# Copies of the identity and mask tiles issued ahead of nine loads on SyncE's queue

## The chip, the cores and the metric

One core of a Trainium2 chip runs the whole program in one launch. The metric is the device time of one execution in microseconds; a figure for a kernel is the median of its runs. TensorE (PE) multiplies matrices into eight banks of accumulators, VectorE (DVE), ScalarE (ACT) and GpSimd (POOL) do the rest, and SyncE (SP) issues every DMA of this kernel from one queue, in the order of the program.

## The reference, cut to what matters

Two transformer layers over an input of 4 x 512 x 256, each an attention and a feed-forward part with a layer norm behind every residual sum:

```python
x = layernorm(x + L0_attn(x))   # 16 heads of 16, causal, biases in the output projection
x = layernorm(x + L0_ffn(x))    # 8 experts, the best 2 of them weighted by a softmax router
x = layernorm(x + L1_attn(x))   # 16 heads of 128, 4 groups of keys and values, causal
x = layernorm(x + L1_ffn(x))    # router with a capacity of 64 per expert, one shared MLP
```

Everything is in 32-bit floats. The kernel reaches that precision with pairs of 16-bit tiles, a high and a low part.

## The kernel before, in words

The 2048 tokens are 16 tiles of 128. The first layer's attention, which the change touches, is a pipeline over slots -6 to 33: slot p works on pair p of heads of the group g = p // 2, and each engine's program is a loop over the slots that does the parts of several groups that are due. There is no scheduler; the order on each engine is that of the code, and engines meet at semaphores.

Before the slots SyncE issues the loads of the first activations (x_t), the projection weights (wqkv) and the constants, then the first two of the 19 weight chunks (512 KB each, into the two halves of `stage`, L359). Then come nine loads that are needed late: `x_tok`, 2 MB, the residual rows, first read by POOL's `add_bias` in slots 27 to 30 (L1835), and eight small ones, biases and router weights, first read by POOL's `small_weights` in slot 18. Behind them, after a wait on `c_ready` (eleven constants made by POOL, the last of them `mask_b` at L1787), stand six moves (L372): the halves of `ident_b`, `future` and `mask_b` are copied to the other 64 partitions, since a matmul that uses half of the array needs its operand there. PE's first scores (`l0_scores`, L515 and L520) wait for all six on `ld_s`.

Then SyncE's own loop over the slots begins: `v_out(g)` writes the values of group g, which DVE has put into `v_tok`, to DRAM (L386), `v_back(g)` reads them back in another layout (L391), `load_chunk` brings the next weight chunk once POOL has split the one before the last, and `load_x` the next activations. There is one `v_tok`: DVE's `l0_values(g)` (L1347) waits until the write of group g - 1 has landed. On DVE the order around that place is: low parts of group 1 (L1307), the key stack of group 0 (`l0_k_stack`, L1339), the values of group 1 (L1347), the low part of the second activation block (L1307, xt_lo), then the row maxima of the first scores (`l0_maxima`, L1365). On PE it is: projection and values of group 1 (L446 to L448), then the first scores, which also wait for the key stack.

Of the kernel before, what the change touches and what calls it, by code (L numbers as in the profile page):

```python
# [11 lines left out]
P = 128  # L12
E = 256
KE = E // P
NB = 4
# [89 lines left out]
Z_ALL = 2  # L105
BIAS_SLOTS = range(27, 31)
SMALL_SLOT = 18
X_SLOTS = {-3: 1, 6: 2, 14: 3}
POOL_HALVES = {slot - 3: half for slot, half in enumerate(
    (n, part) for n in range(NCH) for part in range(2) if part == 1 or n % 2 == 0)}  # L110
# [31 lines left out]
def build(nc, x_tok_d, x_t_d, wqkv_d, wall_d, const_d, bp_d, outb_d, b2_d, rb_d, eb_d, rw0_d, rw1_d, b1_d, out_d):  # L142
    ctx = ExitStack()
    with ctx:
# [198 lines left out]
        @block.sync  # L343
        def _(sp):
            def x_rows(ap, t0, t1):
                return ap.rearrange("p (k t) -> p k t", k=KE)[:, :, t0:t1]

            sp.dma_start(x_rows(xt_f[:, 0, :], 0, P), x_rows(x_t_d[:, 0, :], 0, P)).then_inc(ld_first, 16)
            for k in range(KE):
                sp.dma_start(wqkv_f[:, k * 3 * E:(k + 1) * 3 * E], wqkv_d[:, k * 3 * E:(k + 1) * 3 * E]  # L350
                             ).then_inc(ld_w[k], 16)
            sp.dma_start(consts[:, 0:P], const_d[:, 0:P]).then_inc(ld_i, 16)
            sp.dma_start(x_rows(xt_f[:, 0, :], P, TOK), x_rows(x_t_d[:, 0, :], P, TOK)).then_inc(ld_x[0], 16)
            sp.dma_start(consts[:, P:CONSTS], const_d[:, P:CONSTS]).then_inc(ld_c, 16)
            sp.dma_start(xt_f[:, 1, :], x_t_d[:, 1, :]).then_inc(ld_x[1], 16)

            sp.wait_ge(w_lo_d, KE)
            for cc in range(2):
                sp.dma_start(stage[:, cc * CH:cc * CH + CH], wall_d[:, cc * CH:cc * CH + CH]).then_inc(ld_ch[cc], 16)  # L359
            sp.dma_start(x_tok[:, :].rearrange("p (t e) -> p t e", e=E), x_tok_d).then_inc(ld_xtok, 16)  # L360
            sp.dma_start(bp_bc[:, :], bp_d.partition_broadcast(P)).then_inc(ld_b, 16)
            sp.dma_start(outb_bc[:, :], outb_d.partition_broadcast(P)).then_inc(ld_b, 16)
            sp.dma_start(b2_bc[:, :], b2_d.partition_broadcast(P)).then_inc(ld_b, 16)
            sp.dma_start(rb_bc[:, :], rb_d.partition_broadcast(P)).then_inc(ld_b, 16)
            sp.dma_start(rw_f[:, 0, :], rw0_d).then_inc(ld_b, 16)
            sp.dma_start(rw_f[:, 1, :], rw1_d).then_inc(ld_b, 16)
            sp.dma_start(b1_col[:, :], b1_d).then_inc(ld_b, 16)
            sp.dma_start(eb_f, eb_d).then_inc(ld_b, 16)
            sp.wait_ge(c_ready, C_ALL)
            for src, dst in ((ident_b, ident_s), (future, future_s), (mask_b, mask_s)):  # L370
                for h in range(2):
                    sp.dma_start(dst[ROWS * h:ROWS * (h + 1), :], src[ROWS * (1 - h):ROWS * (2 - h), :]  # L372
                                 ).then_inc(ld_s, 16)

            def load_x(b):
                sp.wait_ge(x_lo_d, x_pieces(b - 1))
                sp.dma_start(xt_f[:, b % 2, :], x_t_d[:, b, :]).then_inc(ld_x[b % 2], 16)

            def load_chunk(cc):
                sp.wait_ge(ch_done, cc - 1)  # L380
                sp.dma_start(stage[:, (cc % 2) * CH:(cc % 2) * CH + CH],
                             wall_d[:, cc * CH:cc * CH + CH]).then_inc(ld_ch[cc % 2], 16)

            def v_out(g):
                sp.wait_ge(a["vt"], g + 1)
                sp.dma_start(v_dram[g * P:(g + 1) * P, :], v_tok).then_inc(v_wr, 16)  # L386

            def v_back(g):
                hold(sp, a["pv"], 3 * (g - 1))
                sp.wait_ge(v_wr, 16 * (g + 1))  # L390
                sp.dma_start(  # L391
                    v_pos[g % 2][:, :, :, 0:D0].rearrange("p u k d -> p (u k) d"),
                    v_dram[g * P:(g + 1) * P, :].rearrange("(n t) (c d) -> (t c) n d", t=8, d=D0)
                ).then_inc(v_ld[g % 2], 16)

            for p in SLOTS:
                g, j = divmod(p, 2)
                for n in range(NCH - 2):
                    if SPLIT_AT[n] == p - 1:
                        load_chunk(n + 2)  # L400
                if j == 1 and 0 <= g + 3 < NT:
                    v_out(g + 3)
                if j == 1 and 0 <= g + 1 < NT:
                    v_back(g + 1)
                if p in (-1, 0):
                    load_x(3 + p)
                if p == BIAS_SLOTS[0]:
                    sp.wait_ge(eb_ready, 1)
                    sp.wait_ge(a["vp"], NT)
                    for q in range(4):  # L410
                        for i in range(3):
                            sp.dma_start(eb3[32 * q + i:32 * q + i + 1, :], eb_p[4 * q:4 * q + 4, i, :]
                                         ).then_inc(eb_moved, 16)


            def l1_turns(u):

                hold(sp, c["pv"], u - 1)
                for src, dst, ready in ((ps_hi, pt_hi, (c["row"], 4 * u + 4)), (ps_lo, pt_lo, (c["tlo"], u + 1))):
                    sp.wait_ge(*ready)  # L420
                    sp.dma_start_transpose(dst[u % 2][:, :].rearrange("p (b q) -> p b q", q=P), src[u % 2]
                                           ).then_inc(l1_turned[u % 2], 16)

            for u in range(NH):
                l1_turns(u)

            sp.wait_ge(c["o"], NT)
            for b in range(NB):
                sp.wait_ge(e["pick"], TT * (b + 1))
                sp.dma_start_transpose(  # L430
                    chosen_t[:, b * TT * TOK:(b + 1) * TT * TOK].rearrange("p (b q) -> p b q", q=P),
                    chosen[:, b * TT * TOK:(b + 1) * TT * TOK]).then_inc(turned_picks[b], 16)

            outputs = [(b * TT, TT) for b in range(NB - 1)] + [(t, 2) for t in range(NT - TT, NT, 2)]
            for t, n in outputs:
                sp.wait_ge(e["x"], t + n)
                sp.dma_start(out_d[:, t:t + n, :],
                             x_tok[:, t * E:(t + n) * E].rearrange("p (t e) -> p t e", e=E)).then_inc(out_done, 16)
            sp.wait_ge(out_done, 16 * len(outputs))
# [1331 lines left out]
        def _(pool):  # L1771
# [58 lines left out]

            def add_bias(b):
                if b == 0:
                    pool.wait_ge(ld_xtok, 16)
                rows = x_tok[:, b * TT * E:(b + 1) * TT * E].rearrange("p (t e) -> p t e", e=E)
                pool.tensor_tensor(rows, rows, bp_bc[:, :].unsqueeze(1).to_broadcast([P, TT, E]), ALU.add  # L1835
                                   ).then_inc(xb_done, 1)
# [191 lines left out]
```

## Time and profile before

| | |
|---|---|
| median of 3 runs | 928.34 us (925.98 to 932.94) |
| profiled execution | 935.09 us |
| its span, first to last instruction | 933.3 us |
| mean granted TensorE clock in it | 0.954 of full speed |
| PE busy | 839.0 us, 90% of the span |
| DVE busy | 698.6 us, 75% |
| all DMA of the span | 67.70 MB, mean 73 GB/s |

Times in a profile row are microseconds from the start of the span. A timeline row gives start, duration, engine, line, operation, what it writes and reads, the count, and in brackets how long the engine idled before it and what released it. SPq is SyncE issuing a DMA; that time is the issue alone, and the data lands later. A half clock is 1.2 GHz on TensorE, full is 2.4 GHz.

### The profile page before, as it was taken

The page shows a single profiled execution, that of the slowest core. Times are in us where ns is not written, and L with a number is a line of the kernel's source. Part 1 is how long each engine was busy: PE and PEld are TensorE (multiplying, and loading weights), DVE is VectorE, ACT ScalarE, POOL GpSimd, SP SyncE. Part 2 cuts the span into 40 slices and gives each one's busy share as a digit, 9 for nine tenths or more (in the row PEclk, how much of TensorE's full clock was granted, in tenths as well). Part 3 has the DMA queues.
Part 4 walks back from the last instruction along what each step waited for, and adds up shares of the span by engine and source line. Part 5 has one row for each costly group of instructions (what it writes and reads, how often), then busy time and mean ns, then how long its engine had stood idle before and what let it go on. Part 6 is the DMA issues. An engine that isn't in the chain of part 4 may idle for free.

```text
span 933.3 us, 22064 instructions
## 1 busy us (share of the span) xinstructions
PE 839.0 (90%) x8221; PEld 519.7 (56%) x8221; DVE 698.6 (75%) x1932; ACT 495.8 (53%) x1176; POOL 391.7 (42%) x735
## 2 busy tenths in 40 slices
PE   5899999997598989879999999999999999994895
PEld 2455555553344444445655776666767766673465
DVE  3677777776667877758989888888888888835536
ACT  3477777764334445337666556555555565522053
POOL 4446565543444745433433333333333333342534
PEclk8899999999788989999999999999999999997798
DMA  7333332320000000005667565656555655520402
GB/s 261 109 93 79 73 79 60 93 31 7 1 1 1 1 1 0 1 1 100 123 115 117 99 112 95 107 97 94 97 97 100 111 94 108 105 53 1 91 1 91
DMA packets 218458, 67.70 MB, mean 73 GB/s; under 512 B 211296, under 2 KB 214384, under 8 KB 218224
## 3 DMA queue, kind: packets, MB, share of 16 engines
q1 hardware_dynamic: 218352, 66.29, 35.8%
q8 instruction: 66, 1.08, 0.5%
q14 instruction: 40, 0.33, 0.1%
HBM read 17.92 MB, written 4.19 MB: 24 GB/s over the span
## 4 chain that ended last, share of the span: by engine, by line
PE 62%; DVE 12%; issue 10%; POOL 7%; DMA 5%; ACT 2%; SPq 1%; POOLq 0%; DVEq 0%; ACTq 0%
PE bank L446 12%; PE bank L447 11%; PE bank L448 11%; DMA att<-w_lo 4%; PE bank L573 4%; PE bank L801 3%; PE bank L803 3%; PE bank L802 3%; DVE nm L1365 3%; PE bank L520 2%; POOL scr L1891 2%; DVE w_lo L1389 2%; PE bank L515 2%; POOL scr L1896 2%; PE bank L496 2%
## 5 line engine op out<-in xcount | busy, mean ns | idle before, releaser
L1103 ACT ACTIVATE att<-att,nm 128x512 f32<-128x512 f32 (+3 forms) x256 | 141.5, 553 | 104.0 <-DVE nm L1378 102.6
L1008 ACT ACTIVATE scr<-bank 128x512 bf16<-128x512 f32 (+3 forms) x210 | 111.5, 550 | 112.6 <-PE bank L803 49.9
L446 PE MATMUL bank<-w_hi,scr 128*128 128x256 bf16 (+1 forms) x480 | 148.1, 309 | 10.7 <-DVE scr L1307 10.0
L447 PE MATMUL bank<-w_lo,scr 128*128 128x256 bf16 (+1 forms) x480 | 148.0, 308 | 0.0
L448 PE MATMUL bank<-w_hi,scr 128*128 128x256 bf16 (+1 forms) x480 | 147.8, 308 | 0.0
L1365 DVE TENSOR_REDUCE nm<-bank 128x1 f32<-128x512 f32 (+3 forms) x256 | 110.6, 484 | 40.1 <-PE bank L520 40.1
L1378 DVE CUSTOM_DVE_ANT_0 att<-bank,consts 128x512 f32<-128x512 f32 (+3 forms) x256 | 113.4, 483 | 15.0 <-PE bank L448 15.0
L1940 POOL TENSOR_SCALAR wqkv_hi<-att,rr 128x512 bf16<-128x512 f32 (+3 forms) x128 | 65.6, 532 | 138.6 <-DVE rr L1395 138.6
L1307 DVE TENSOR_TENSOR scr<-bank,scr 128x256 bf16<-128x256 f32 (+1 forms) x146 | 77.4, 540 | 58.2 <-ACT scr L1008 58.0
L1054 ACT ACTIVATE att<-bank 128x512 f32<-128x512 f32 (+1 forms) x192 | 90.8, 528 | 52.8 <-PE bank L557 52.6
L1940 POOL TENSOR_SCALAR w_hi<-att,rr 128x512 bf16<-128x512 f32 (+3 forms) x128 | 65.6, 532 | 106.5 <-DVE rr L1395 106.5
L801 PE MATMUL bank<-att,w_hi 128*128 128x384 bf16 (+2 forms) x320 | 84.1, 273 | 9.1 <-DMA att<-w_lo 8.5
L802 PE MATMUL bank<-att,w_hi 128*128 128x384 bf16 (+2 forms) x320 | 87.2, 273 | 0.0
L803 PE MATMUL bank<-att,w_lo 128*128 128x384 bf16 (+2 forms) x320 | 83.9, 273 | 0.0
L447 PE MATMUL bank<-w_lo,w_hi 128*128 128x512 bf16 (+3 forms) x256 | 76.6, 299 | 0.0
L446 PE MATMUL bank<-w_hi 128*128 128x512 bf16 (+3 forms) x256 | 73.3, 299 | 0.4 <-DVE w_lo L1307 0.4
L448 PE MATMUL bank<-w_hi,w_lo 128*128 128x512 bf16 (+3 forms) x256 | 73.3, 299 | 0.0
L1135 ACT ACTIVATE scr<-bank 128x512 f32<-128x512 f32 x64 | 38.1, 597 | 64.9 <-PE bank L448 37.2
L1307 DVE TENSOR_TENSOR w_lo<-bank,w_hi 128x512 bf16<-128x512 f32 x96 | 66.4, 692 | 7.2 <-ACT w_hi L1008 6.6
L1008 ACT ACTIVATE w_hi<-bank 128x512 bf16<-128x512 f32 x96 | 55.8, 582 | 25.4 <-PE bank L448 25.2
L446 PE MATMUL bank<-xt_hi,w_hi 128*128 128x512 bf16 x176 | 67.3, 382 | 1.2 <-DVE xt_lo L1307 1.0
L447 PE MATMUL bank<-xt_lo,w_hi 128*128 128x512 bf16 x176 | 67.2, 382 | 0.0
(206 smaller groups left out, 2060.8 us busy)
## 6 DMA issues: line engine op xcount, KB each, us to landing
scr<-wall_in SPq DMA_DIRECT2D x19, 512.0 KB, 4.7
x_tok<-x_tok_in SPq DMA_DIRECT2D x1, 2048.0 KB, 10.5
v_by_token<-scr SPq DMA_DIRECT2D x16, 128.0 KB, 1.8
scr<-v_by_token SPq DMA_DIRECT2D x16, 128.0 KB, 3.3
scr<-x_t_in SPq DMA_DIRECT2D x3, 512.0 KB, 5.9
out<-x_tok SPq DMA_DIRECT2D x3, 512.0 KB, 2.6
scr<-wqkv_in SPq DMA_DIRECT2D x2, 384.0 KB, 3.7
att<-w_hi SPq DMA_TRANSPOSE x32, 3.3
```

The source lines that it names most:

```text
L446: pe.matmul(out, l_hi, r_hi, start=start, stop=False, skip_group_check=check)
L447: pe.matmul(out, l_hi, r_lo, start=False, stop=False, skip_group_check=check)
L448: return pe.matmul(out, l_lo, r_hi, start=False, stop=stop, skip_group_check=check)
L801: pe.matmul(out, v1_hi[:, vs], hi, start=(kt, q0) == (0, 0), stop=False, skip_group_check=True)
L802: pe.matmul(out, v1_hi[:, vs], lo, start=False, stop=False, skip_group_check=True)
L803: last = pe.matmul(out, v1_lo[:, vs], hi, start=False, stop=(kt == TT - 1), skip_group_check=True)
L1008: return act.activation(out, in_, ACT.Copy)
L1103: last = act.activation(at, at, ACT.Exp, bias=nm[:, j % 2, qt:qt + 1], scale=-1.0, accum_out=rs[:, j % 2, qt:qt + 1])
L1307: return dve.tensor_tensor(out, bank_cols, hi, ALU.subtract)
L1365: last = dve.tensor_reduce(nm0[:, p % 2, h, qt:qt + 1], bank[n % 2][:, col:col + w], AX.X, ALU.max)
L1378: last = dve.tensor_tensor_reduce(s_sb[j % 2][:, S_OFF[qt]:S_OFF[qt] + w], bank[turn][:, col:col + w], mask[:, 512 - w:512], -scale, HUGE, ...
L1940: pool.tensor_scalar(ps_hi[j % 2][:, at], s_sb[j % 2][:, at], rr[:, j % 2, qt:qt + 1], 1.0, ALU.mult, ALU.mult).then_inc(c["row"], 1)
```

## The change

The six moves and their wait now stand directly behind the two weight chunks. The nine loads leave that place and go into the loop over the slots: `x_tok` in four pieces of 512 KB in slots 3, 9, 15 and 21, the eight small loads one each in slots 4 to 11, always as the last thing of SyncE's slot. POOL's first `add_bias` waits for four pieces instead of one load. The work of the other engines is the same.

```diff
+ROW_SLOTS = (3, 9, 15, 21)
+SMALL_LOADS = 4
...
-            sp.dma_start(x_tok[:, :].rearrange("p (t e) -> p t e", e=E), x_tok_d).then_inc(ld_xtok, 16)
-            sp.dma_start(bp_bc[:, :], bp_d.partition_broadcast(P)).then_inc(ld_b, 16)
...
-            sp.dma_start(eb_f, eb_d).then_inc(ld_b, 16)
             sp.wait_ge(c_ready, C_ALL)
             for src, dst in ((ident_b, ident_s), (future, future_s), (mask_b, mask_s)):
                 for h in range(2):
                     sp.dma_start(dst[ROWS * h:ROWS * (h + 1), :], src[ROWS * (1 - h):ROWS * (2 - h), :]
                                  ).then_inc(ld_s, 16)
+
+            def load_rows(b):
+                sp.dma_start(x_tok[:, b * TT * E:(b + 1) * TT * E].rearrange("p (t e) -> p t e", e=E),
+                             x_tok_d[:, b * TT:(b + 1) * TT, :]).then_inc(ld_xtok, 16)
...
+            def load_small(i):
+                sp.dma_start(*small[i]).then_inc(ld_b, 16)
...
                 if p in (-1, 0):
                     load_x(3 + p)
+                if p in ROW_SLOTS:
+                    load_rows(ROW_SLOTS.index(p))
+                if p - SMALL_LOADS in range(8):
+                    load_small(p - SMALL_LOADS)
...
                 if b == 0:
-                    pool.wait_ge(ld_xtok, 16)
+                    pool.wait_ge(ld_xtok, 16 * NB)
```

On SyncE, behind the second weight chunk and up to the first write of values, the queue read before:

```order
L359 DMA scr<-wall_in 128x1024
L360 DMA x_tok<-x_tok_in 128x4096
L361 DMA bp_bc<-bp_in 128x256
...
L367 DMA b_col<-b_in 128x8
L368 DMA scr<-eb_in 16x128
L372 DMA scr<-ident_b 64x128 [waits c_ready]
L372 DMA scr<-ident_b 64x128
L372 DMA scr<-scr 64x128 x2
L372 DMA past<-past 64x128 x2
L386 DMA v_by_token<-scr 128x256 [waits l0_vt] x2
```

and reads now:

```order
L361 DMA scr<-wall_in 128x1024
L365 DMA scr<-ident_b 64x128 [waits c_ready]
L365 DMA scr<-ident_b 64x128
L365 DMA scr<-scr 64x128 x2
L365 DMA past<-past 64x128 x2
L390 DMA v_by_token<-scr 128x256 [waits l0_vt] x2
```

The six moves and the write of the values (v_by_token) have nine issues fewer ahead of them. In slots 3 to 5 of the same queue, where scr<-wall_in is a weight chunk and scr<-v_by_token the values read back, it read before:

```order
L386 DMA v_by_token<-scr 128x256 [waits l0_vt]
L391 DMA scr<-v_by_token 128x16x16 [waits v_wr,l0_pv]
L381 DMA scr<-wall_in 128x1024 [waits ch_done]
L386 DMA v_by_token<-scr 128x256 [waits l0_vt]
L391 DMA scr<-v_by_token 128x16x16 [waits v_wr,l0_pv]
```

and reads now:

```order
L390 DMA v_by_token<-scr 128x256 [waits l0_vt]
L395 DMA scr<-v_by_token 128x16x16 [waits v_wr,l0_pv]
L369 DMA x_tok<-x_tok_in 128x1024
L377 DMA bp_bc<-bp_in 128x256
L385 DMA scr<-wall_in 128x1024 [waits ch_done]
L390 DMA v_by_token<-scr 128x256 [waits l0_vt]
L395 DMA scr<-v_by_token 128x16x16 [waits v_wr,l0_pv]
L377 DMA outb_bc<-outb_in 128x256
```

A quarter of x_tok and the first small load stand behind the read of the values of slot 3 and ahead of the next weight chunk.

## Rows read from the trace of the kernel before

**Rows 1.** The page, busy time (share of the span) and count, PE.
```profile
PE 839.0 (90%) x8221; PEld 519.7 (56%) x8221; DVE 698.6 (75%) x1932; ACT 495.8 (53%) x1176; POOL 391.7 (42%) x735
```
**Rows 2.** Timeline of SyncE's queue, 0 to 30 us.
```profile
8.42 0.43 SPq L360 DMA_DIRECT2D x_tok<-x_tok_in  x1
...
14.72 1.22 SPq L372 DMA_DIRECT2D scr<-ident_b  x2
```
**Rows 3.** The chain that ended last, 10 to 60 us: start, us, what.
```profile
17.89 0.60 SPq L372
18.54 3.93 DMA v_by_token<-scr
...
29.59 0.42 PE bank L446
...
41.98 0.22 PE bank L446
...
55.70 1.30 DVE nm L1365 x2
```
**Rows 4.** Timeline of PE, 0 to 60 us.
```profile
6.62 0.38 PE L446 MATMUL bank<-wqkv_hi,xt_hi 128*128 128x512 bf16 x1 [1.82 <-DVE wqkv_lo L1307]
...
16.27 0.27 PE L448 MATMUL bank<-wqkv_hi,xt_lo 128*128 128x256 bf16 x1
22.41 0.26 PE L515 MATMUL bank<-past,ident_b 64*128 64x128 bf16 x1 [5.86 <-DMA past<-past]
```
**Rows 5.** Timeline of DVE, 0 to 60 us.
```profile
16.56 1.22 DVE L1339 COPY scr<-bank 128x1024 bf16<-128x1024 bf16 x1
22.49 0.42 DVE L1347 COPY scr<-bank 128x256 f32<-128x256 f32 x1 [4.71 <-DMA v_by_token<-scr]
...
23.96 1.28 DVE L1365 TENSOR_REDUCE nm<-bank 128x1 f32<-128x512 f32 x2
26.17 1.42 DVE L1365 TENSOR_REDUCE nm<-bank 128x1 f32<-128x384 f32 x4 [0.92 <-PE bank L520]
28.12 0.76 DVE L1365 TENSOR_REDUCE nm<-bank 128x1 f32<-128x256 f32 x2 [0.54 <-PE bank L520]
31.60 1.29 DVE L1365 TENSOR_REDUCE nm<-bank 128x1 f32<-128x512 f32 x2 [2.72 <-PE bank L520]
```
**Rows 6.** Timeline of POOL, 0 to 60 us.
```profile
10.56 0.29 POOL L1787 CAST past<-consts 128x128 bf16<-128x128 f32 x1
```
**Rows 7.** DMA issues, whole span: engine, count, KB each, median us to landing.
```profile
scr<-wall_in SPq DMA_DIRECT2D x19, 512.0 KB, 4.7
x_tok<-x_tok_in SPq DMA_DIRECT2D x1, 2048.0 KB, 10.5
v_by_token<-scr SPq DMA_DIRECT2D x16, 128.0 KB, 1.8
...
past<-past SPq DMA_DIRECT2D x2, 16.0 KB, 4.1
```
**Rows 8.** Stretches: length, busy of five engines, PE's clock, DMA share, GB/s.
```profile
8.00:10.00 2.00, 2.00 (x8) 0.88 (x6) 1.00 (x2) 1.41 (x3) 0.46 (x1) 0.50 0.96 312
...
22.00:24.00 2.00, 0.77 (x6) 0.27 (x6) 1.51 (x3) 0.00 (x0) 0.00 (x0) 0.50 0.10 34
...
32.00:34.00 2.00, 1.50 (x49) 1.10 (x45) 2.00 (x6) 1.06 (x2) 1.78 (x3) 1.00 0.00 0
```
**Rows 9.** The chain that ended last, from 60 us on.
```profile
68.26 1.30 DVE nm L1365 x2
```
**Rows 10.** SyncE's waits, 60 to 205 us: total us, times, longest.
```profile
SPq L386 <- DVE scr L1347: 117.2, 12, 11.7
```
**Rows 11.** Timeline of SyncE's queue, 30 to 260 us.
```profile
62.40 0.38 SPq L391 DMA_DIRECT2D scr<-v_by_token  x1
64.85 0.33 SPq L381 DMA_DIRECT2D scr<-wall_in  x1
```
**Rows 12.** Timeline of POOL, 36 to 205 us.
```profile
75.25 1.89 POOL L1803 TENSOR_TENSOR w_hi<-scr,one_f 128x1024 bf16<-128x1024 f32 x1
```

More of the change, by code:

```diff
@@ L359, in _ @@
                 sp.dma_start(stage[:, cc * CH:cc * CH + CH], wall_d[:, cc * CH:cc * CH + CH]).then_inc(ld_ch[cc], 16)
-            sp.dma_start(x_tok[:, :].rearrange("p (t e) -> p t e", e=E), x_tok_d).then_inc(ld_xtok, 16)
-            sp.dma_start(bp_bc[:, :], bp_d.partition_broadcast(P)).then_inc(ld_b, 16)
[L362 to L367, printed above, removed]
-            sp.dma_start(eb_f, eb_d).then_inc(ld_b, 16)
             sp.wait_ge(c_ready, C_ALL)
@@ L373, in _ @@
                                  ).then_inc(ld_s, 16)
+            def load_rows(b):
+                sp.dma_start(x_tok[:, b * TT * E:(b + 1) * TT * E].rearrange("p (t e) -> p t e", e=E),
+                             x_tok_d[:, b * TT:(b + 1) * TT, :]).then_inc(ld_xtok, 16)
+            small = ((bp_bc[:, :], bp_d.partition_broadcast(P)), (outb_bc[:, :], outb_d.partition_broadcast(P)),
+                     (b2_bc[:, :], b2_d.partition_broadcast(P)), (rb_bc[:, :], rb_d.partition_broadcast(P)),
+                     (rw_f[:, 0, :], rw0_d), (rw_f[:, 1, :], rw1_d), (b1_col[:, :], b1_d), (eb_f, eb_d))
+            def load_small(i):
+                sp.dma_start(*small[i]).then_inc(ld_b, 16)
             def load_x(b):
```

## The prediction, made before the changed kernel ran

> **What bounds the kernel now.** I read the page first: PE is busy for 839.0 of 933.3 us [rows 1], so whatever is to be won lies where PE stands still. The timeline of PE for the first 60 us shows the largest hole: its last matmul of the start begins at 16.27, the next at 22.41, after 5.86 us of idling that a move of the mask tile ended [rows 4]. DVE's timeline shows a second wait beside it. DVE finishes the key stack at 17.78 (16.56 + 1.22) and then stands until 22.49, when the write of the first values to DRAM has landed and frees `v_tok` [rows 5]. So two waits end within 0.1 us of each other, and both hang on SyncE: the chain of waits runs through the issue of the last move (17.89, 0.60 us) and the write of the values (issued 18.54, landed 3.93 later) [rows 3]. The queue's own timeline tells why these are late. The nine loads are issued from 8.42 on, and the first move only at 14.72 [rows 2], though what the moves wait for, POOL's last constant, was there at 10.85 (10.56 + 0.29) [rows 6].
>
> From slot 0 on the slots repeat: the same row maxima of the chain start at 55.70 and at 68.26, so two slots take 12.56 us [rows 3, 9]. All loads there are counted from what the engines have finished, not from a clock, so a slot that begins earlier stays earlier.
>
> **The change part by part.**
>
> *Nine issues leave the front of the queue.* They held SyncE from 8.42 to 14.72, 6.30 us [rows 2]. The moves still have to wait for POOL's constant at 10.85 [rows 6]; with 0.05 us to see it the first starts at 10.9. All six moves and the first write of values behind them are issued 14.72 - 10.9 = 3.8 us earlier: the last move at 17.89 - 3.8 = 14.1, the write at 18.54 - 3.8 = 14.7 [rows 3].
>
> *What they meet in the DMA engines.* Before, 2 MB of x_tok stood ahead, landing 10.5 us after its issue [rows 7], at 18.9. That is gone. The two weight chunks are still ahead; they land a median 4.7 us after issue [rows 7], about 12.7, before the later moves are issued. A move of this kind took 4.1 us to land behind x_tok, and the write of values took 3.93 there but 1.8 as the median of its 16 [rows 3, 7]. So the last move lands between 14.1 + 1.8 = 15.9 and 14.1 + 4.1 = 18.2, and the write between 14.7 + 1.8 = 16.5 and 14.7 + 3.93 = 18.6. I take the low ends, since the write's 15 other landings are with an emptier queue, as it would be here.
>
> *What ends last then.* PE's first scores also need the key stack, which DVE has at 17.78, and DVE comes to the values of group 1 only when that stack is done [rows 5]. Both low ends lie ahead of 17.78, so neither transfer ends a wait any more: DVE goes on at about 17.75 instead of 22.49. That is 4.75 us earlier for the values, for the low part of the activations behind them and for the first row maxima, which start near 19.2 instead of 23.96 [rows 5]. At the late ends it would be 18.6, and the gain 3.8. PE starts at 17.85 instead of 22.41; its scores are done before DVE looks at them, as they were before, so DVE's shift counts. POOL's next step of the chain waits for the maxima; all later steps on POOL and ACT wait for PE or DVE. The gain of this part: **4.75 us** (3.8 to 4.75).
>
> *The clock behind the gap.* After its idle time PE ran at half clock: 0.50 in the row from 22 us, and full again in that from 32 us [rows 8]. In between DVE waited for PE three times, 0.92, 0.54 and 2.72 us [rows 5]. The last wait holds a projection of six matmuls at 0.42 us each, which take 0.22 at full clock [rows 3]; that would give back 6 x 0.20 = 1.2 us, and the other two waits at most their half, 0.7. So the clock is worth between 0 and 1.9 us. The gap shrinks from 5.86 to about 1.3 us, but a second one follows at once, since PE has two banks for these scores and DVE comes to them only at 19.2. The nearest row is the gap of 1.82 us ahead of 6.62 [rows 4]; PE had half clock soon behind it, 0.50 from 8 us [rows 8]. So I expect a half-clock stretch here too, but ending earlier in the work, and take **0.5 us**. The Trainium skill, "TensorE: Matmul & The Clock Gate", section "HAM oscillation", says that waits for data that let the array idle bring it back to the low clock, so that what follows starts cold; by that rule alone the shorter gap would keep full clock and the 1.9 us would all come.
>
> *Twelve loads in the slots.* SyncE now issues twelve DMAs there. The nine took 6.30 us, so twelve should take some 8.4 (an estimate from that mean); SyncE waited 117.2 us for DVE in these slots [rows 10], so the issue is covered. They bring no new waits on SyncE. In the transfers a piece of x_tok goes in behind the read of the values at 62.40 and ahead of the chunk at 64.85 [rows 11]. POOL wants that chunk at 75.25 [rows 12]. A chunk lands in 4.7 us, a piece is of the same 512 KB, and 64.85 + 2 x 4.7 = 74.25 is still ahead of 75.25. Cost: 0, with 1 us of cover left in that worst sum. The small loads are far smaller, and slot 18 reads them seven slots (44 us) after the last; slot 27 reads x_tok six slots (38 us) after its last piece.
>
> **The sum.** 4.75 + 0.5 = 5.25 us. The profiled execution would go from 935.09 to 929.8 us. It lies 6.75 us above the median of the runs shown; taken off that median the forecast is 928.34 - 5.3 = **923.0 us**, -0.57%.
>
> **The rivals.**
>
> *The landings keep their length* (the moves 4.1 us, the write 3.93, because the delay is the copies' own and not the queue's). For it: x_tok had landed by 18.9, 1 us after the last move was issued, and the move still took until 22 [rows 2, 3, 7]. Against it: the median of 1.8 us for the same write [rows 7]. Then the gain is 3.8, and the time 924.5 us.
>
> *The clock gives more.* The half-clock stretch falls away entirely, 4.75 + 1.9 = 6.65, 921.7 us; if the shift also takes away two of the later half-clock stretches that lie where PE changes from one stage to the next, each of about 3.4 us and so worth up to 1.7, it is 10.0 and 918.3 us. For it: the mean clock was 0.954, so some stretches are there to be lost. Against: nothing in the change touches those stages.
>
> *The clock takes it back.* The same shift can put three such stretches more into later stages: 3 x 1.7 = 5.1, and 928.2 us remain, no change.
>
> *Slower: the chunks come late.* Place: the four chunks behind the pieces of x_tok, the first at 64.85. POOL's split of that chunk stands ahead of its work on the next maxima, for which PE waits. If a piece held the queue as long as all of x_tok did, 10.5 us, the chunk would land at 64.85 + 10.5 + 4.7 = 80.05, 4.8 us after POOL wants it; four times that is 19.2, less 5.25, so +13.9 and 942.3 us. It decides from a delay of 1.3 us a piece on (5.25 / 4), and costs over 1% from 3.6 us on ((9.3 + 5.25) / 4). Against it: a piece has the size of a chunk, and that lands in 4.7 [rows 7]. The Trainium skill, "DMA: Bandwidth & Descriptors", section "Rules for kernel authors", advises one transfer of a megabyte or more over several small ones, which speaks against cutting x_tok into four. By that rule the pieces cost more in total than the 10.5 us of the whole, and the four chunk landings of 4.7, 18.8 us in sum, agree; it matters only if the cover above is gone.
>
> *That the change does not do what it says*, because the moves wait for something else: PE's row names the mask move [rows 4], and its source was ready at 10.85, so I give it no chance of its own.
>
> **How the numbers follow.** The forecast has 0.60, the unchanged landings 0.12, more clock 0.13, clock taken back 0.11, late chunks 0.04. A measurement of this kernel can tell about 1% (9.3 us) from no change. Faster by that means below 919.1: the far end of the third case, and runs of the forecast that fall low, as runs of one kernel differ (925.98 to 932.94): 0.13. Slower by that: 0.04. Within: 0.83. The range runs from 917.5 (the clock case less a little of the runs' spread) to 928.5 (the clock taken back), and leaves out some 2 in 10.
>
> **What would show it right or wrong.** In the profile of the changed kernel the first move should be issued near 10.9, the first values written near 14.7, PE's first scores should start near 17.9 after a gap of about 1.3 us, released by DVE's key stack, and DVE's first row maxima near 19.2. Two slots should still take 12.56 us, and no wait for a chunk should appear on POOL or ACT. The prediction fails if DVE or PE is still released by a DMA at 18 to 22 us, if two slots take longer, or if the 5 us at 24 us are no longer there at the end.

## The result and the profile after

The changed kernel takes 927.86 us, the median of 22 runs (923.23 to 932.58); the kernel before takes 932.25 us over 22 runs (925.98 to 935.02). The ratio is 0.9962, with a 95% interval of 0.9945 to 0.9979: 0.38% faster, which is 3.5 us, and between 2.0 and 5.1 us by the interval; the two medians themselves lie 4.39 us apart. The 928.34 us shown ahead of the prediction was the median of three runs only, and it lay 3.9 us below that of 22. The profiled execution of the changed kernel took 925.53 us, its span 923.7 us, at a mean granted clock of 0.966 (0.954 before).

The timeline of SyncE's queue is the first to read, in the columns of [rows 2]:

```profile
10.88 1.18 SPq L365 DMA_DIRECT2D scr<-ident_b  x2
...
13.38 1.24 SPq L365 DMA_DIRECT2D past<-past  x2
14.66 4.07 SPq L390 DMA_DIRECT2D v_by_token<-scr  x2
...
58.51 1.05 SPq L369 DMA_DIRECT2D x_tok<-x_tok_in  x1
...
60.54 0.33 SPq L385 DMA_DIRECT2D scr<-wall_in  x1
```

The first move goes out 3.8 us sooner than in [rows 2], and the write of the first values is issued at 14.66, directly behind the moves. From slot 3 on a piece of x_tok stands ahead of a weight chunk. The timeline of PE, as in [rows 4]:

```profile
16.54 0.27 PE L456 MATMUL bank<-wqkv_hi,xt_lo 128*128 128x256 bf16 x1
18.11 0.23 PE L523 MATMUL bank<-past,ident_b 64*128 64x128 bf16 x1 [1.29 <-DVE scr L1347]
...
20.53 0.23 PE L523 MATMUL bank<-past,ident_b 64*128 64x128 bf16 x1 [1.95 <-DVE nm L1373]
```

The gap of 5.86 us that a move ended is now 1.29 us, and what ends it is DVE's key stack (L1347 here). A second gap, 1.95 us, follows, in which PE waits for DVE's row maxima to free a bank. The timeline of DVE, as in [rows 5]:

```profile
16.83 1.22 DVE L1347 COPY scr<-bank 128x1024 bf16<-128x1024 bf16 x1
17.96 0.41 DVE L1355 COPY scr<-bank 128x256 f32<-128x256 f32 x1
18.29 1.57 DVE L1315 TENSOR_TENSOR xt_lo<-scr,xt_hi 128x1024 bf16<-128x1024 f32 x1
19.79 1.28 DVE L1373 TENSOR_REDUCE nm<-bank 128x1 f32<-128x512 f32 x2
21.67 1.42 DVE L1373 TENSOR_REDUCE nm<-bank 128x1 f32<-128x384 f32 x4 [0.61 <-PE bank L528]
23.63 0.76 DVE L1373 TENSOR_REDUCE nm<-bank 128x1 f32<-128x256 f32 x2 [0.54 <-PE bank L528]
27.11 1.29 DVE L1373 TENSOR_REDUCE nm<-bank 128x1 f32<-128x512 f32 x2 [2.72 <-PE bank L528]
```

The 4.71 us behind the key stack are gone: the copy of the values (L1355) follows at once. The first row maxima start at 19.79 instead of 23.96, 4.17 us sooner. The three waits for PE behind them are 0.61, 0.54 and 2.72 us; in [rows 5] they were 0.92, 0.54 and 2.72.

The chain of waits (start, duration, what) shows the slots:

```profile
51.39 1.30 DVE nm L1373 x2
...
63.95 1.30 DVE nm L1373 x2
```

These answer to 55.70 and 68.26 in [rows 3, 9]: the same two maxima are each 4.31 us sooner, and two slots still take 12.56 us. The shift stays between 4.30 and 4.35 us up to about 194 us.

The two profiled executions differ by more than that, 935.09 - 925.53 = 9.6 us. The shift first falls to 3.5 us at 217: the changed kernel has a half-clock stretch from 202 to 206 us (granted clock 0.72 from 202 to 208), and the kernel before has none there. Then it grows to 9.65 us by about 303. A window over that stretch (length; busy time and instructions of PE, weight loads, DVE, ACT, POOL; PE's granted clock; DMA share; GB/s) shows what they are. Before:

```profile
205.00:300.00 95.00, 72.32 (x648) 37.73 (x648) 66.01 (x187) 40.82 (x87) 42.16 (x73) 0.86 0.02 3
```

After:

```profile
205.00:300.00 95.00, 72.65 (x668) 38.68 (x673) 67.52 (x198) 41.75 (x88) 44.58 (x79) 0.94 0.02 3
```

In the same 95 us PE was granted 0.86 of full speed before and 0.94 after, and every engine got through more instructions. The change moves nothing there, and the profile before lies 2.8 us above its kernel's median while the one after lies 2.3 below its own. The 5.3 us beyond the front's 4.3 are thus put down to two executions that differ, not to the change: the whole 9.6 us lie outside the interval of 2.0 to 5.1, and the 4.3 us of the front inside it.

### The profile page after: what moved, and what is told of

The parts are those of the page before. It is cut to its first block, busy times and chain, and to the rows that moved or that the text cites. A ratio compares the mean times of both kernels' runs of the same rounds, so it can differ in the third digit from the quotient of the medians.

```text
span 923.7 us, 21971 instructions
## 1 busy us (share of the span) xinstructions
PE 822.8 (89%) x8125; PEld 516.7 (56%) x8221; DVE 696.6 (75%) x1932; ACT 496.1 (54%) x1176; POOL 392.6 (43%) x735
## 3 DMA queue, kind: packets, MB, share of 16 engines
q8 instruction: 66, 1.08, 0.5%
## 4 chain that ended last, share of the span: by engine, by line
PE 62%; DVE 12%; issue 11%; POOL 7%; DMA 5%; ACT 2%; SPq 0%; POOLq 0%; DVEq 0%; ACTq 0%
PE bank L455 12%; PE bank L456 11%; PE bank L454 10%; DMA att<-w_lo 4%; PE bank L581 4%; PE bank L809 3%; PE bank L811 3%; PE bank L810 3%; DVE nm L1373 3%; PE bank L528 2%; PE bank L523 2%; POOL scr L1899 2%; DVE w_lo L1397 2%; PE bank L504 2%; POOL scr L1904 2%
## 5 line engine op out<-in xcount | busy, mean ns | idle before, releaser
L454 PE MATMUL bank<-w_hi,scr 128*128 128x256 bf16 (+1 forms) x471 | 142.8, 303 | 10.9 <-DVE scr L1315 10.0
L455 PE MATMUL bank<-w_lo,scr 128*128 128x256 bf16 (+1 forms) x478 | 145.7, 305 | 0.7 <-issue 0.2
L456 PE MATMUL bank<-w_hi,scr 128*128 128x256 bf16 (+1 forms) x476 | 144.9, 304 | 0.1
L1315 DVE TENSOR_TENSOR scr<-bank,scr 128x256 bf16<-128x256 f32 (+1 forms) x146 | 77.3, 540 | 58.7 <-ACT scr L1016 58.6
L454 PE MATMUL bank<-w_hi 128*128 128x512 bf16 (+1 forms) x255 | 72.9, 299 | 0.0
L456 PE MATMUL bank<-w_hi,w_lo 128*128 128x384 bf16 (+1 forms) x255 | 72.9, 299 | 0.0
L1315 DVE TENSOR_TENSOR w_lo<-bank,w_hi 128x512 bf16<-128x512 f32 x96 | 66.4, 692 | 7.1 <-ACT w_hi L1016 6.5
L1016 ACT ACTIVATE w_hi<-bank 128x512 bf16<-128x512 f32 x96 | 55.8, 582 | 25.3 <-PE bank L456 25.2
L456 PE MATMUL bank<-xt_hi,w_lo 128*128 128x512 bf16 x176 | 67.1, 381 | 0.0
```

The lines of the kernel that those rows point to most:

```text
L454: pe.matmul(out, l_hi, r_hi, start=start, stop=False, skip_group_check=check)
L455: pe.matmul(out, l_hi, r_lo, start=False, stop=False, skip_group_check=check)
L456: return pe.matmul(out, l_lo, r_hi, start=False, stop=stop, skip_group_check=check)
L1016: return act.activation(out, in_, ACT.Copy)
L1315: return dve.tensor_tensor(out, bank_cols, hi, ALU.subtract)
```

## The experiments

The theory behind all of them: the gain is made at the start alone, because two waits on SyncE's queue end together there, PE's for the moves and DVE's for the write of the values. The rivals: one of the two waits carries it; the spreading over the slots is what helps; or the twelve loads cost something in the slots that eats a part of a larger gain.

| run | ratio to before, 95% interval |
|---|---|
| changed kernel once more | 0.9957 (0.9937 to 0.9978) |
| moves only | 1.0040 (1.0013 to 1.0067) |
| own buffer for group 1's values | 0.9999 (0.9975 to 1.0023) |
| nine loads in one block in slot 3 | 0.9953 (0.9927 to 0.9979) |
| x_tok loaded twice | 0.9958 (0.9933 to 0.9984) |
| POOL's low part waits | 0.9952 (0.9927 to 0.9978) |
| low part of x behind the maxima | 0.9961 (0.9941 to 0.9982) |
| shorter front | 0.9911 (0.9877 to 0.9944), again 0.9933 (0.9906 to 0.9959) |
| shorter front, low part of x in place | 0.9937 (0.9911 to 0.9963) |

**The changed kernel once more**, unedited, as the mark for the others of its series.

> The changed kernel once more, beside the other three. Theory: the gain is the 4.3 us by which DVE's first row maxima and everything behind them came earlier in its profile, and the rest of its 9.6 us is TensorE's clock in later stages; so -4.3 us, a ratio of 0.995, within 0.994 and 0.998. Rival: the whole 9.6 us of the profile belong to the change; ratio 0.990.

It took 927.6 us over 12 runs. In its profile the slots lie 4.18 to 4.24 us ahead of [rows 3], although its start ran about 1.1 us later than in the first profile (first maxima at 20.94). The ratio of 0.9957 (0.9937 to 0.9978) excludes the 0.990 of the rival. The four profiled executions with this front (these two, and those with nine loads in one block and with x_tok loaded twice, below) have the key stack begin between 15.49 and 17.98 and the slots 3.75 to 5.21 us ahead of [rows 3]. So the time at which a start arrives varies between executions by about as much as the terms in dispute, and steps of the front are better measured from DVE's key stack than from the start of the span.

**Moves only.** The nine loads are back at the front, but behind the moves. Against the changed kernel:

```diff
                     sp.dma_start(dst[ROWS * h:ROWS * (h + 1), :], src[ROWS * (1 - h):ROWS * (2 - h), :]
                                  ).then_inc(ld_s, 16)
+            sp.dma_start(x_tok[:, :].rearrange("p (t e) -> p t e", e=E), x_tok_d).then_inc(ld_xtok, 16)
+            sp.dma_start(bp_bc[:, :], bp_d.partition_broadcast(P)).then_inc(ld_b, 16)
...
+            sp.dma_start(eb_f, eb_d).then_inc(ld_b, 16)
...
-                if p in ROW_SLOTS:
-                    load_rows(ROW_SLOTS.index(p))
-                if p - SMALL_LOADS in range(8):
-                    load_small(p - SMALL_LOADS)
```

> The six moves go ahead, the nine loads stay in front of the slots, directly behind the moves. Theory (two waits, and DVE's wait for the write of the values is the one that counts): PE's first scores start at 18.1, but the write of the values is issued only at 14.7 + 6.3 = 21.0 and lands behind the 2 MB of x_tok, near 25.4, so DVE's values of group 1 come at 25.4 instead of 22.5 and the kernel is 2.9 us slower than before, ratio 1.003. Rival (the moves alone carry the gain): 4.3 us faster, ratio 0.995.

935.44 us, ratio 1.0040, slower than before. The timeline of SyncE's queue:

```profile
14.29 0.59 SPq L365 DMA_DIRECT2D x_tok<-x_tok_in  x1
...
19.25 6.84 SPq L386 DMA_DIRECT2D v_by_token<-scr  x2
```

the timeline of DVE:

```profile
25.32 0.42 DVE L1347 COPY scr<-bank 128x256 f32<-128x256 f32 x1 [9.21 <-DMA v_by_token<-scr]
25.66 1.22 DVE L1307 TENSOR_TENSOR xt_lo<-scr,xt_hi 128x1024 bf16<-128x1024 f32 x1
```

and that of PE:

```profile
16.16 0.23 PE L515 MATMUL bank<-past,ident_b 64*128 64x128 bf16 x1 [1.29 <-DVE scr L1339]
...
27.53 0.29 PE L515 MATMUL bank<-past,ident_b 64*128 64x128 bf16 x1 [10.89 <-DVE nm L1365]
```

PE no longer waits for a move, 1.29 us as in the changed kernel. But the write of the values is issued at 19.25, behind the loads, and lands behind x_tok's 2 MB, so DVE stands for 9.21 us and PE, with its two banks full, for 10.89 us. The slots begin 2.55 us later than before. The sooner moves alone are worth nothing: the wait goes from the moves to the write, which lands 2.8 us later here than in the kernel before.

**Own buffer for group 1's values**, in the kernel before: DVE puts them into columns of a weight tile that is filled much later, so it need not wait for the write of group 0; the queue is as before.

```diff
+        v_tok1 = w_hi[:, 18 * CH:18 * CH + 2 * E].bitcast(F32)
...
-                hold(dve, v_wr, 16 * g)
+                hold(dve, v_wr, 0 if g == 1 else 16 * g)
-                dve.tensor_copy(v_tok, bank[2][:, 0:E]).then_inc(a["vt"], 1)
+                dve.tensor_copy(v_tok1 if g == 1 else v_tok, bank[2][:, 0:E]).then_inc(a["vt"], 1)
```

> On the kernel before, with its order of the loads: the values of group 1 get a buffer of their own (columns of the last weight chunk's tile, which are written much later), so DVE does not wait for the write of group 0's values. PE's first scores still wait for the moves until 22.4. Theory: DVE goes on at 17.8 and has the low part of the second block by 19.6, then waits for PE's first scores, ready at about 23.0 instead of DVE's own start of 23.96: gain about 0.9 us, ratio 0.999. Rival (DVE's wait alone carries the gain): 4.3 us, ratio 0.995.

932.42 us, ratio 0.9999: nothing. DVE's timeline:

```profile
17.51 0.42 DVE L1348 COPY w_hi<-bank 128x256 f32<-128x256 f32 x1
...
23.49 1.29 DVE L1366 TENSOR_REDUCE nm<-bank 128x1 f32<-128x512 f32 x2 [4.08 <-PE bank L521]
```

and PE's:

```profile
22.71 0.26 PE L516 MATMUL bank<-past,ident_b 64*128 64x128 bf16 x1 [6.36 <-DMA past<-past]
```

DVE's wait for the write is gone, and 4.08 us of waiting for PE's first scores stand in its place, since PE waits 6.36 us for the mask's move. With the run above this settles the first rival: neither wait alone carries the gain; it comes only when both go.

**Nine loads in one block.** The moves stay ahead; all nine loads, x_tok in one piece of 2 MB, are issued together in slot 3. Against the changed kernel:

```diff
-                if p in ROW_SLOTS:
-                    load_rows(ROW_SLOTS.index(p))
-                if p - SMALL_LOADS in range(8):
-                    load_small(p - SMALL_LOADS)
+                if p == 3:
+                    late_loads()
```

> The moves ahead as in the change, but all nine loads in one block in slot 3, x_tok as one transfer of 2 MB. Theory (only the front counts, the place of the loads in the slots costs nothing): the same gain as the change, 4.3 us, ratio 0.995; the chunk behind the block lands near 71, about when POOL wants it. Rival (the spreading is part of the gain): the chunk is late by about 5 us once, POOL and then PE wait, and nothing is left of the gain; ratio 1.000.

928.3 us, ratio 0.9953, against 0.9957 for the change in the same series. SyncE's queue:

```profile
59.07 1.04 SPq L367 DMA_DIRECT2D x_tok<-x_tok_in  x1
...
64.20 0.42 SPq L383 DMA_DIRECT2D scr<-wall_in  x1
```

and POOL, which splits that chunk:

```profile
71.51 1.89 POOL L1807 TENSOR_TENSOR w_hi<-scr,one_f 128x1024 bf16<-128x1024 f32 x1
```

The block holds SyncE for 5.1 us, and the chunk behind it landed in 7.2 us, at 71.4, in time for POOL to begin it at 71.51; two slots still took 12.57 us. So the spreading is not what helps: any late place does, down to a cover that is nearly used up here.

**x_tok loaded twice.** Every piece is loaded again one slot later, once its first load has landed.

```diff
+                if p - 1 in ROW_SLOTS:
+                    sp.wait_ge(ld_xtok, 16 * (2 * ROW_SLOTS.index(p - 1) + 1))
+                    load_rows(ROW_SLOTS.index(p - 1))
...
-                    pool.wait_ge(ld_xtok, 16 * NB)
+                    pool.wait_ge(ld_xtok, 32 * NB)
```

> The change, and each of the four pieces of x_tok is loaded a second time in the slot after, so the moved traffic of 2 MB is doubled. Theory (the loads in the slots cost nothing): ratio to before as the change's, 0.995, and two slots take 12.56 us. Rival (the pieces hold back chunks, values or SyncE's queue by a us or so each): 4 us slower than the change, ratio 0.999 or more.

927.67 us, ratio 0.9958. The chain of waits:

```profile
63.06 1.30 DVE nm L1376 x2
...
75.63 1.30 DVE nm L1376 x2
```

Two slots take 12.57 us with twice the x_tok traffic in them. The loads in the slots cost nothing that these runs can see (the interval is about 2.4 us to either side), and no larger gain is seen to be hidden by them.

**POOL's low part waits.** From the copy of the values to the first maxima DVE takes 23.96 - 22.49 = 1.47 us in [rows 5] and 19.79 - 17.96 = 1.83 in the changed kernel. Between them lies the low part of xt (L1315), 1.22 us before and 1.57 after, and POOL's split of weight chunk 0 now runs beside it. Here POOL begins the low part of that chunk only behind it.

```diff
                     pool.wait_ge(ch_hi[n % 2], n // 2 + 1)
+                    if n == 0:
+                        pool.wait_ge(x_lo_d, 3)
                     pool.tensor_tensor(w_lo[:, at], slot, w_hi[:, at], ALU.subtract).then_inc(ch_done, 1)
```

> On the change: POOL waits with the low part of weight chunk 0 until DVE has made the low part of the second activation block, so the two do not run side by side. Theory (they slow each other when side by side): DVE's takes 1.22 us again instead of 1.57 and POOL's 2.12 instead of 2.98, and DVE's first maxima start 0.35 us earlier; in the whole time 0.35 us, not to be told from the change, ratio 0.995. Rival (the longer times have another cause, such as a transfer): both stay long.

928.55 us, ratio 0.9952, the change's own. DVE's timeline:

```profile
18.08 0.42 DVE L1355 COPY scr<-bank 128x256 f32<-128x256 f32 x1 [0.83 <-DMA v_by_token<-scr]
18.42 1.22 DVE L1315 TENSOR_TENSOR xt_lo<-scr,xt_hi 128x1024 bf16<-128x1024 f32 x1
```

DVE's step is back at 1.22 us, but the run can't say which of POOL's two steps had stretched it: the write of the values landed late in this execution, so DVE began at 18.42, when POOL's high part was over as well (at 17.99). It also shows that the write still ends DVE's wait, by 0.83 us, when it takes 3.6 us to land; it took 2.0 in the first profile of the changed kernel, behind the same issues.

**POOL's high part waits too**, one profiled execution: the same wait put ahead of the high part.

```diff
                     pool.wait_ge(ld_ch[n % 2], 16 * (n // 2 + 1))
+                    if n == 0:
+                        pool.wait_ge(x_lo_d, 3)
                     pool.tensor_tensor(w_hi[:, at], slot, one_f[:, 0:1].to_broadcast([P, CH]), ALU.mult
```

> On the change: POOL waits for DVE's low part of the second activation block already ahead of the high part of weight chunk 0, not only ahead of its low part. In the run that waited ahead of the low part alone, the write of the values landed late, and DVE began only when POOL's high part was over, so it could not tell which of POOL's two steps holds DVE up. Theory (POOL's high part holds DVE until its own end): with it gone DVE's low part takes 1.22 us wherever it starts, right behind the copy of the values, and the first maxima start 1.5 us after that copy begins instead of 1.83; POOL's parts take 1.89 and 2.12. Rival (DVE's 1.57 came from the low part of the chunk, or from a transfer): DVE's step is near 1.57 if it follows the values' copy at once.

Its one time, 932.32 us beside a single 926.86 of the kernel before, says nothing, as runs of either kernel spread that far. What counts is DVE's timeline:

```profile
18.07 0.41 DVE L1355 COPY scr<-bank 128x256 f32<-128x256 f32 x1
18.40 1.22 DVE L1315 TENSOR_TENSOR xt_lo<-scr,xt_hi 128x1024 bf16<-128x1024 f32 x1
19.53 1.28 DVE L1373 TENSOR_REDUCE nm<-bank 128x1 f32<-128x512 f32 x2
```

Here DVE did not wait for the write, as in the changed kernel, and POOL's high part came behind it (from 19.76). The maxima start 1.46 us after the copy of the values began, as in [rows 5], instead of the changed kernel's 1.83. So 0.37 us of the front are POOL's split holding DVE. That it is the high part no run separates; the rows below say it, as the low part was itself held until DVE's step had ended.

**Low part of x behind the maxima.** On DVE the low part of the second activation block moves one slot on, behind the first maxima.

```diff
-                if p < 0 and p in X_SLOTS:
-                    x_low(X_SLOTS[p])
+                if p - 1 < 0 and p - 1 in X_SLOTS:
+                    x_low(X_SLOTS[p - 1])
```

> On the change: DVE makes the low part of the second activation block one slot later, behind the first three groups of row maxima instead of ahead of them, where DVE waited 2.7 us for PE. Theory (DVE's work ends last at the front now): its maxima start near 18.6 instead of 19.8, as soon as PE's first scores are there; 1.2 us more than the change's 4.3, ratio 0.994, and 0.9987 to the change. Rival (PE's projection at half clock ends last there anyway): no difference to the change.

929.03 us, ratio 0.9961, where 0.994 was expected: no gain over the change is to be seen. DVE's timeline:

```profile
18.06 1.29 DVE L1373 TENSOR_REDUCE nm<-bank 128x1 f32<-128x512 f32 x2 [0.23 <-PE bank L528]
...
22.90 1.22 DVE L1315 TENSOR_TENSOR xt_lo<-scr,xt_hi 128x1024 bf16<-128x1024 f32 x1
...
25.71 1.29 DVE L1373 TENSOR_REDUCE nm<-bank 128x1 f32<-128x512 f32 x2 [1.59 <-PE bank L528]
```

The maxima begin 0.65 us after the copy of the values (at 17.41) instead of 1.83, so 1.2 us were won at that place. From that copy to the first maxima of the chain's rows above (50.24 here) 32.83 us pass, and 32.41 to 33.87 in the four executions with the changed kernel's front: these differ among themselves by more than the move could give. The low part costs its 1.22 us later, and half-clock stretches lie there too. What this move is worth in total stays open.

**Shorter front.** Beside the edit above, POOL makes the second copies of the first group's queries and keys (high parts) ahead of its last three constants, the first value write is issued ahead of the moves, and PE's first stack no longer waits for those three constants.

```diff
+            sp.wait_ge(a["vt"], 1)
+            sp.dma_start(v_dram[0:P, :], v_tok).then_inc(v_wr, 16)
             sp.wait_ge(c_ready, C_ALL)
...
-                        pe.wait_ge(c_ready, C_ALL)
+                        pe.wait_ge(c_ready, C_ALL - 3)
...
+            duplicates(0)
             pool.wait_ge(ld_c, 16)
             pool.tensor_copy(upper_b[:, :], upper_f).then_inc(c_ready, 1)
```

> The later low part of the run before this, and the front pulled further: POOL copies the duplicates of group 0 ahead of the last three constants, and SyncE writes the first values ahead of the moves. Theory (what ends last at the front is now PE's key stack, which waited for those duplicates): PE's first stack starts at 10.4 instead of 11.8, the first scores near 17.0, and 1.2 + 1.1 us come on top of the change's 4.3; ratio 0.993. Rival (the moves, issued 0.7 us later, or the projection of group 1 end last): no more than the run with the later low part alone.

> The front pulled further, timed once more beside the next one, since its first timing had only 6 runs. Theory: its profile had DVE's start of the slots 7.7 us earlier than before, so 7.7 us less, ratio 0.992, below the change's 0.996 by more than the intervals. Rival (the low ratio came from the clock in few runs): 0.994 or more.

923.3 us over 6 runs and 926.05 over 12 in a later series, ratios 0.9911 and 0.9933. In the first profile PE's timeline reads:

```profile
16.09 0.21 PE L526 MATMUL bank<-past,ident_b 64*128 64x128 bf16 x1 [2.50 <-DMA past<-past]
```

The scores wait for a move again, 2.50 us, 2.75 in the second profile: with DVE sooner, the moves that were hidden in the changed kernel end last. The slots lie 7.7 us ahead of [rows 3] in the first profile and 5.32 us in the second; the first execution's start also came early (key stack at 13.61, 15.12 in the second).

**Shorter front, low part of x in place.** The same without moving DVE's low part.

> The front pulled further, but the low part of the second activation block stays ahead of DVE's first row maxima, as in the change. Theory (DVE's work and PE's first scores end about together there): DVE has the key stack at 14.7, the values at 15.1 and the low part at 16.3 to 16.6, and PE's scores are ready at 16.6, so the first maxima start near 16.6 as with the later low part; ratio 0.992, no difference to the run beside it. Rival (the later low part is worth its 1.2 us here too): ratio 0.9935.

927.57 us, ratio 0.9937, from the same series as the 0.9933: no difference between the two can be seen. DVE's timeline:

```profile
18.33 1.65 DVE L1318 TENSOR_TENSOR xt_lo<-scr,xt_hi 128x1024 bf16<-128x1024 f32 x1
19.91 1.29 DVE L1376 TENSOR_REDUCE nm<-bank 128x1 f32<-128x512 f32 x2
```

and POOL's:

```profile
17.01 1.90 POOL L1815 TENSOR_TENSOR w_hi<-scr,one_f 128x1024 bf16<-128x1024 f32 x1
18.98 2.98 POOL L1819 TENSOR_TENSOR w_lo<-scr,w_hi 128x1024 bf16<-128x1024 f32 x1
```

DVE's step is again stretched, to 1.65 us, beside POOL's high part. The shorter fronts have the lowest ratios of all, 0.993 against 0.996 of the change, but their intervals overlap with the change's; they are ahead of the kernel before by more than their intervals, and ahead of the change only by their middle.

## Why the prediction was right and wrong, step by step

**The issues at the front: right.** First move at 10.9 forecast and 10.88 measured, the values written at 14.7 and 14.66.

**The landings: right, at the low end taken.** The issues of the whole span (count, KB each, median us to landing), as in [rows 7]:

```profile
scr<-wall_in SPq DMA_DIRECT2D x19, 512.0 KB, 4.7
v_by_token<-scr SPq DMA_DIRECT2D x16, 128.0 KB, 1.8
...
x_tok<-x_tok_in SPq DMA_DIRECT2D x4, 512.0 KB, 4.9
...
past<-past SPq DMA_DIRECT2D x2, 16.0 KB, 1.8
```

The mask's moves landed in 1.8 us instead of 4.1, and the first write of values in 2.0 instead of 3.93. The rival that the 4.1 belongs to the copies themselves is out. In the moves-only run the write of the values issued behind the nine loads took from 19.25 to about 25.3: what stands ahead in the queue makes the difference, though which of the nine loads no run separates. It is not all of it, as the low end was not certain: in the run where POOL's low part waits, the write took 3.6 us with the changed kernel's queue ahead of it, and DVE went on only at 18.08.

**What ends last: right in kind.** PE is released by the key stack after 1.29 us (1.3 forecast), and DVE goes from the stack to the values without a wait.

**The 4.75 us: too large by 0.58. This is the first term that failed.** The maxima start at 19.79, forecast 19.2, a shift of 4.17 us. Two differences make it. DVE came to the values at 17.96 instead of 17.75, 0.21 us, as the key stack ended at 18.05 instead of 17.78; that is the spread of a start. From there to the maxima DVE took 1.83 us instead of the 1.47 of [rows 5], 0.36 us, and this is no spread: all four profiled executions with this front have 1.83. DVE's low part of xt took 1.57 us, where the forecast took over the 1.22 that it has when nothing runs beside it. The working moved DVE's steps to a new time without laying POOL's timeline beside them. It would have shown POOL's split of the first weight chunk there:

```profile
16.89 1.89 POOL L1811 TENSOR_TENSOR w_hi<-scr,one_f 128x1024 bf16<-128x1024 f32 x1
18.87 2.98 POOL L1815 TENSOR_TENSOR w_lo<-scr,w_hi 128x1024 bf16<-128x1024 f32 x1
```

POOL's high part ends at 18.78 and DVE's low part, begun at 18.29, ends at 19.86, 1.08 us later: little less than its full length behind POOL's. The run in which POOL's whole split waited took 0.37 us off this place. The Trainium skill, "SBUF — State Buffer", section "Who interferes with whom", states that a VectorE instruction with two inputs in SBUF and a GpSimd instruction that reads SBUF exclude each other, the later one standing until the first is through, and that a reduction on VectorE never does this. The rows agree but for 0.14 us: DVE's step ended 1.08 us behind POOL's, where its full length is 1.22.

**The clock, 0.5 us: 0.14 in this profile, and no fixed term.** From the maxima to the slots the shift grows from 4.17 to 4.31 us. Two windows, in the columns of [rows 8], show that the half-clock stretch is still there:

```profile
22.00:24.00 2.00, 1.24 (x26) 0.73 (x21) 1.46 (x6) 1.02 (x1) 0.00 (x0) 0.51 0.48 123
...
28.00:30.00 2.00, 1.63 (x45) 1.18 (x44) 1.87 (x6) 0.68 (x2) 1.84 (x1) 0.78 0.00 0
```

The granted clock is 0.51 from 22 us, behind gaps of 1.29 and 1.95 us, and on its way back from 28 us. It begins later in the work than before, since the first scores now run at full clock: DVE's first wait for PE fell from 0.92 to 0.61, and the shift was 4.49 us at the maxima behind the third wait (31.60 before, 27.11 now). That wait is 2.72 us in both kernels, as the projection lies at half clock in both. The stretch also ends later in the work, and 0.18 us were lost again at the next maxima, a shift of 4.31. In DVE's timeline before:

```profile
33.50 1.42 DVE L1365 TENSOR_REDUCE nm<-bank 128x1 f32<-128x384 f32 x4
```

in the changed kernel:

```profile
29.19 1.42 DVE L1373 TENSOR_REDUCE nm<-bank 128x1 f32<-128x384 f32 x4
```

and in the second profile of the changed kernel the wait behind the projection:

```profile
27.43 1.29 DVE L1373 TENSOR_REDUCE nm<-bank 128x1 f32<-128x512 f32 x2 [1.89 <-PE bank L528]
```

There full clock came back during the projection (0.93 from 26 to 28 us), the wait was 1.89 instead of 2.72 us, and the shift grew by 1.16 us between the first maxima (3.02) and the slots (4.18). In the executions with nine loads in one block and with x_tok loaded twice it changed by +0.25 and -0.30. So the 0.5 us lie inside what four executions of this front show, and a single number was more than these rows could give. The Trainium skill, "TensorE: Matmul & The Clock Gate", section "HAM oscillation", says that waits for data leave what follows cold, and the 0.51 agrees with that. The prediction's reading of it, that the shorter gap would keep full clock and all 1.9 us would come, is out: the clock fell behind gaps of 1.29 and 1.95 us, and no execution gave more than 1.16. The two rivals on later stretches both show in the first pair of profiles, 0.8 us taken from 202 us on and some 6 given behind that, but the interval of the ratio leaves out both the 10.0 us of the one and the nothing of the other.

**The twelve loads at nothing: right.** The chunk behind the first piece was issued at 60.54 and landed 6.2 us later, at 66.7; POOL begins on it at 70.94, 4.2 us on, where the working's worst sum left 1 us. Doubling the loads and putting all in one block changed nothing. The rival that ends slower falls: a piece takes 4.9 us to land, and no wait for a DMA stands on PE, POOL or ACT between 40 and 205 us. The Trainium skill's advice, "DMA: Bandwidth & Descriptors", section "Rules for kernel authors", that one large transfer is better than several small, could not show here, since both forms were hidden: 4 x 4.9 us in pieces, 9.8 us as one block, and the same time for the kernel.

**The sum and its base: this step failed too, and by the most.** 5.25 us were forecast and 4.31 are in the trace. The 0.9 us between them are the two terms above, in this one profile; the interval of the ratio, 2.0 to 5.1 us, holds the second figure and leaves out the first by little, and that of the second series (0.9937 to 0.9978) holds both. The sum was then taken off a median of three runs, 928.34, when 22 runs give 932.25; that base was 3.9 us low, more than either term. So 923.0 was 4.9 us too low in the absolute, 0.9 for the terms and 3.9 for the base. That 927.86 still lies within the range of 917.5 to 928.5, near its upper end, owes something to luck: the range was built on that low base, and its upper end was to be a clock that takes the gain back, which the rows of the front do not show.

**What can be told from no change.** The prediction put it at about 1%. With 22 runs on each side the interval is 0.17% to either side, so 0.38% is a gain, though a small one. **This step failed as well:** the 0.83 for a change that can't be told from none stood on a bound some six times too wide. Its own forecast of 0.57% should have been called a small gain that enough runs would show; the interval leaves 1 out.

## What to carry to other kernels

A small copy that the first work waits for belongs ahead of bulk loads in its queue; where the loads then go matters little as long as they are hidden. When two waits end together, take away both: either one alone gave 1.0040 and 0.9999 here, both gave 0.9962. When an engine's steps move to another time, lay the other engines' rows of that time beside them before taking over their durations, and take the base of a sum from many runs, not from three.

## What the runs showed of the hardware that was not expected

DVE's and POOL's steps with two inputs in SBUF went one behind the other where they met. DVE's low part of xt ended 1.08 us after POOL's high part in the changed kernel, 1.09 in its second profile and 1.07 in the shorter front without the moved step, though it had begun about 0.5 us ahead of that end. POOL's low part was then held in turn: 2.98 us, against 2.12 where DVE's step was not beside it. Beside row maxima, which read the accumulators, POOL's low part kept its 2.12.

It goes the other way round as well. With the low part of x behind the maxima, DVE began that step at 22.90, and a cast on POOL that takes 0.22 us elsewhere began at 23.05 and ended at 24.19, just behind DVE's step (24.12):

```profile
23.05 1.14 POOL L1834 CAST scr<-nm 128x8 bf16<-128x8 f32 x1 [2.61 <-DVE nm L1373]
```

The time at half clock differs widely between executions of one kernel: over the 22 runs of the changed kernel the mean granted clock went from 0.959 to 0.970, by which some 55 to 76 us of their spans of 921.4 to 930.8 us were at half clock (an estimate from clock and span). The times of the same runs go from 923.23 to 932.58 us, which is more than the whole change, and it is why a difference between two profiles can't be taken as the gain unless it is placed, row by row, where the change acts.
